# Causal mask of the transposed scores by 26 contraction rows of constant steps

## The chip, the cores and the metric

The kernel runs on one core of a Trainium2 chip. The metric is the device time of one execution in microseconds (us). The engines are named as in the profile: PE is TensorE (PEld its weight loads), DVE VectorE, ACT ScalarE, POOL GpSimd, SP SyncE.

## What is computed

64 images are cut into 196 patches of 16 x 16 with four shifted copies, normalised and projected to 192 numbers; 128 rows of text follow. Over these 324 rows run one attention layer with 12 heads of 16 and one layer of 64 soft experts. The change touches the attention alone:

```python
qkv = xn @ W_attn + b_attn
q, k = rope(q), rope(k)
att = einsum('bhqd,bhkd->bhqk', q, k) / sqrt(hd)
att = where(causal, att, -inf)                  # tril
att = concatenate([sink_col, att], axis=-1)     # one learned logit per head in front
att = softmax(att, axis=-1)[..., 1:]
y = einsum('bhqk,bhkd->bhqd', att, v)
```

## The kernel before

The program has three parts: a preamble that builds weights and constants, a loop over `step(b)` for b from -3 to 64 (embedding, attention and routing of 64 batches, one a step), and a second block with the experts and the last sum. Each engine has its own program. In one step the engines work at several batches: attention of b, routing of b-1, q, k, v of b+1 and b+2, embedding of b+2, image loads for b+3. The order on each engine is written out by hand, and semaphores (`Signal`) with a count for each batch carry the dependences.

Queries and keys are held split into three bf16 parts. `qst` and `kst` (two buffers each) stack six products of parts in 96 rows (`SLOTS` x `HD`); three rows carry the sink in the key of column 0 (`SINK_ROW`), three the negated maximum of each query's row (`MAX_ROW`), which makes `STACK` = 102 rows. Rows 102 to 127 are not read. Keys are 325 with the sink, in three tiles of 128 (`KTILES`); the first query that a tile's keys can see is 0, 127 and 255.

PE runs the 12 heads of a step twice. First half, `scores`: queries on the partitions, 99 rows contracted; DVE adds the mask `late` and takes each row's negated maximum (line 996). POOL splits the maxima in three parts, PE transposes them (`maxima`), and ACT sends them into `qst` by DMA (`store_maxima`, line 734), for heads 0 to 5 and 6 to 11. Second half, `scores_t`: keys on the partitions, 102 rows contracted; the mask is added by products of `causal` (-1e30 above the diagonal) with slices of the identity `ident_b`, accumulated over all of a diagonal tile. A head has seven matmuls (lines 491 to 497) into two PSUM banks; heads alternate between two pairs of banks. ACT exponentiates a head in one instruction (`prob`). Between the heads PE does other work in program order: embedding matmuls (line 431) behind heads 0 to 4, the second `maxima` behind head 2, the strips' sums behind head 4, `values` (line 513) behind heads 5, 6, 7, 9, 10, 11, transposes for routing behind heads 6 and 8. Behind the last head come the experts' inputs, the transposes of `xhat` (line 534), the projections and the output.

`scores_t` waits for `max_in` at heads 0 and 6, for DVE's maxima at heads 0 and 1, and from head 2 on for the exponential of the head two before:

```python
if h in (0, NH // 2):
    max_in[h // (NH // 2)].wait(pe, b)
if h < 2:
    max_ready.wait(pe, b, NH - 1 + h)
else:
    exp_ready.wait(pe, b, h - 1)
```

In the preamble DVE sets rows 96 to 127 of `kst[0]`, POOL those of `kst[1]` and of both `qst`. POOL then waits for `slot_sq` from DVE and raises the slot norms to a power (line 1208, `slot_norm`). DVE waits for `slot_norm`, scales the slots (line 935), and then builds `window_w`, the weights of the embedding (lines 940, 945 and 953), which PE's first embedding needs. PE, ACT, DVE and SP wait for `pool_prepared` before the loop.

Of the kernel before, what the change touches and what calls it, by code (L numbers as in the profile page):

```python
# [22 lines left out]
BF16 = mybir.dt.bfloat16  # L23
ACT = mybir.ActivationFunctionType
ALU = mybir.AluOpType
# [11 lines left out]
T = PATCHES + TXT  # L37
# [6 lines left out]
NH = 12  # L44
# [6 lines left out]
SINK_ROW = SLOTS * HD  # L51
MAX_ROW = SINK_ROW + PARTS
STACK = MAX_ROW + PARTS
KEYS = T + 1
KTILES = [(0, 128, 0), (128, 128, 127), (256, KEYS - 256, 255)]
# [7 lines left out]
EXPC = 295  # L63
# [15 lines left out]
def early_fusion_kernel(nc, x, txt, gamma, beta, W, bias, nscale, nbias, Wa, ba, Wproj, bp, sinks, rezero, slots, scale,  # L79
# [7 lines left out]
    with ExitStack() as ctx:  # L87
        def sb(name, shape, dt=F32, c=ctx):
            return c.enter_context(nc.sbuf_tensor(name, shape, dt))

        ps = ctx.enter_context(nc.psum_tensor("ps", [128, 8, 512], F32))
# [3 lines left out]
        with ExitStack() as layers:  # L95
# [8 lines left out]
            ident_b = sb("ident_b", [128, 128], BF16, layers)  # L104
            causal = sb("causal", [128, 128], BF16, layers)
            late = sb("late", [128, KEYS], F32, layers)
# [4 lines left out]
            with ExitStack() as work:  # L111
# [24 lines left out]
                rot = tmp("rot", [128, PACKS, T])  # L136
# [3 lines left out]

                kst = [tmp(f"kst{i}", [128, NH, 3 * 128], BF16) for i in range(2)]
                qst = [tmp(f"qst{i}", [128, NH, T], BF16) for i in range(2)]
                vaug = [tmp(f"vaug{i}", [128, 3, NH, STRIP]) for i in range(2)]
                prob = tmp("prob", [128, 8, 2 * EXPC])
                yraw = tmp("yraw", [128, 3, T])
# [275 lines left out]
                def _(pe):  # L421
# [56 lines left out]
                    def scores_t(b, i, h):  # L478

                        bank = SC + 2 * (h % 2)  # L480
# [3 lines that stand above are left out]
                            max_ready.wait(pe, b, NH - 1 + h)  # L484
                        else:
                            exp_ready.wait(pe, b, h - 1)
                        k0, k1, k2 = (kst[i][0:STACK, h, 128 * k:128 * (k + 1)] for k in range(3))
                        q = qst[i][0:STACK, h]
                        n0 = T - EXPC
                        c1, c2 = n0, n0 + T - KTILES[1][2]  # L490
                        pe.matmul(ps[:, bank, 0:EXPC], k0, q[:, 0:EXPC], start=True, stop=False)  # L491
                        pe.matmul(ps[:, bank, 0:127], causal[:], ident_b[:, 1:128], start=False, stop=True)  # L492
                        pe.matmul(ps[:, bank + 1, 0:n0], k0, q[:, EXPC:T], start=True, stop=True)
                        pe.matmul(ps[:, bank + 1, c1:c2], k1, q[:, KTILES[1][2]:T], start=True, stop=False)  # L494
                        pe.matmul(ps[:, bank + 1, c1:c1 + 128], causal[:], ident_b[:], start=False, stop=True)  # L495
                        pe.matmul(ps[:, bank + 1, c2:EXPC], k2, q[:, KTILES[2][2]:T], start=True, stop=False)  # L496
                        pe.matmul(ps[:, bank + 1, c2:EXPC], causal[:], ident_b[:, 0:EXPC - c2], start=False,  # L497
                                  stop=True).then_inc(st_mm.sem, 1)
# [389 lines left out]
                def _(dve):  # L888
# [8 lines left out]
                    def prepare():  # L897
# [4 lines left out]
                        dve.memset(kst[0][SINK_ROW:128], 1.0)  # L902
# [14 lines left out]
                        dve.memset(kst[0][SINK_ROW:MAX_ROW], 0.0)  # L917
# [200 lines left out]
                def _(pool):  # L1118
# [73 lines left out]

                    def prepare():
# [8 lines left out]
                        pool.memset(kst[1][SINK_ROW:128], 1.0)  # L1202
                        pool.memset(kst[1][0:SINK_ROW, :, KEYS:3 * 128], 0.0)
                        pool.memset(kst[1][0:SINK_ROW, :, 0:1], 0.0)
                        pool.drain()
                        pool.memset(kst[1][SINK_ROW:MAX_ROW], 0.0)
                        pool.wait_ge(slot_sq, 1)
                        pool.tensor_tensor(sn[:], sn[:], half_c[:], ALU.pow).then_inc(slot_norm, 1)
                        for i in range(2):
                            pool.memset(qst[i][SINK_ROW:128], 1.0)  # L1210
# [291 lines left out]
```

## Time and profile before

| | |
|---|---|
| Three runs, us | 2919.38, 2918.28, 2923.62 |
| Median, us | 2919.38 |
| Span of the profiled execution, us | 2920.0 |
| Mean granted clock of PE | 0.968 |
| Busy: PE, PEld | 2694.3 us (92%), 1976.1 us (68%) |
| Busy: DVE, ACT, POOL | 1737.9 us (60%), 1549.9 us (53%), 950.7 us (33%) |

The profiled execution has no time of its own beside its span; the span lies within the runs. Busy time of PE counts matmuls from start to modelled end, and since they are pipelined, a matmul's own length holds much that overlaps the next one. "Idle before" of an instruction is the time its engine had nothing to do ahead of it, and the name behind the arrow is what ended that wait. Weight loads (PEld) run beside the matmuls.

### The profile page before, as it was taken

To read this page: it belongs to the slowest core of one execution; us is meant where nothing else is said; L and a number is where in the kernel's file an instruction comes from. 1 tells how busy PE (TensorE), PEld (TensorE's weight loads), DVE (VectorE), ACT (ScalarE), POOL (GpSimd) and SP (SyncE) were. 2 spreads that over 40 slices of the span, in tenths; PEclk is the share of its full clock that TensorE was granted. 3 is DMA by queue.
4 is the path that set the end of the run, shared out by engine and by line. 5 is a ranking of instruction groups with operands and counts; after the bars stand their busy time and mean duration, and the time that the engine had idled before them with its cause. 6 is when DMAs were issued, how large, how long until landed. Compare 5 with 4: busy or idle time off the path is not lost. (4 is left out here: it accounts for less than half of the span.)

```text
span 2920.0 us, 72392 instructions
## 1 busy us (share of the span) xinstructions
PE 2694.3 (92%) x25078; PEld 1976.1 (68%) x25078; DVE 1737.9 (60%) x7898; ACT 1549.9 (53%) x3185; POOL 950.7 (33%) x1814
## 2 busy tenths in 40 slices
PE   6799999999999999999999999999999998699955
PEld 5577777777777777777777777777777775355522
DVE  7466666666666666666666666666666665211133
ACT  2466666666666666666666666666666654111100
POOL 3333333333333333333333333333333332000000
PEclk8899999999999999999999999999999997699988
DMA  4333333333333333333333333333333321699988
GB/s 108 94 96 93 95 99 99 99 98 98 98 96 98 98 97 98 97 96 97 98 98 97 96 98 94 96 94 96 95 94 95 99 81 40 191 318 319 290 240 286
DMA packets 380043, 355.46 MB, mean 122 GB/s; under 512 B 37820, under 2 KB 345021, under 8 KB 379678
## 3 DMA queue, kind: packets, MB, share of 16 engines
q1 hardware_dynamic: 342310, 292.68, 36.1%
q10 hardware_dynamic: 37368, 58.15, 6.4%
q8 instruction: 201, 3.29, 0.5%
q14 instruction: 164, 1.34, 0.2%
HBM read 194.45 MB, written 40.30 MB: 80 GB/s over the span
## 5 line engine op out<-in xcount | busy, mean ns | idle before, releaser
L996 DVE CUSTOM_DVE_ANT_0 ps<-ps,late 128x325 f32<-128x325 f32 (+2 forms) x2304 | 748.5, 395 | 7.9 <-PE ps L474 4.0
L719 ACT ACTIVATE prob<-ps 128x590 f32<-128x590 f32 x768 | 500.8, 660 | 182.4 <-PE ps L497 168.0
L431 PE MATMUL ps<-window_w,xp 108*98 108x193 f32 x2304 | 497.4, 334 | 0.6 <-DVE window_w L953 0.6
L474 PE MATMUL ps<-kst,qst 99*128 99x325 bf16 (+2 forms) x2304 | 330.8, 253 | 38.3 <-DVE negmax L996 31.4
L431 PEld LDWEIGHTS ps<-window_w,xp 108*98 108x98 f32 x2304 | 335.8, 165 | 3.7 <-issue 1.5
L474 PEld LDWEIGHTS ps<-kst,qst 99*128 99x128 bf16 (+1 forms) x2304 | 199.7, 106 | 184.0 <-DVE negmax L996 136.7
L996 DVE DVE_READ_ACCUMULATOR2_ANT negmax<- 128x1 f32 (+1 forms) x2304 | 317.3, 138 | 0.0
L513 PE MATMUL ps<-prob,vaug 128*32 128x324 f32 (+2 forms) x4608 | 285.6, 340 | 0.0
L672 PE MATMUL ps<-xt,wqk 97*128 97x324 f32 (+1 forms) x768 | 251.9, 451 | 1.7 <-ACT xt L719 1.7
L491 PE MATMUL ps<-qst,kst 102*128 102x295 bf16 x768 | 228.8, 298 | 25.4 <-ACT prob L719 22.4
L1188 POOL TENSOR_TENSOR rot<-by 128x324 f32<-128x324 f32 x64 | 56.4, 881 | 599.4 <-DVE by L1095 599.4
L719 ACT ACTIVATE xp<-xw 108x1764 f32<-108x1764 f32 x64 | 220.8, 3450 | 0.0
L494 PE MATMUL ps<-qst,kst 102*128 102x197 bf16 x768 | 189.6, 247 | 0.0
L491 PEld LDWEIGHTS ps<-qst,kst 102*128 102x128 bf16 x768 | 77.9, 101 | 157.6 <-issue 53.9
L492 PE MATMUL ps<-ident_b,causal 128*128 128x127 bf16 x768 | 171.5, 223 | 0.0
L495 PE MATMUL ps<-ident_b,causal 128*128 128x128 bf16 x768 | 170.4, 222 | 0.0
L672 PEld LDWEIGHTS ps<-xt,wqk 97*128 97x128 f32 (+1 forms) x768 | 133.5, 193 | 43.4 <-issue 3.2
L1084 DVE RECIPROCAL rden<-ps 98x12 f32<-98x12 f32 (+1 forms) x192 | 43.4, 226 | 194.4 <-PE ps L690 194.4
L496 PE MATMUL ps<-qst,kst 102*128 102x69 bf16 x768 | 151.7, 197 | 0.0
L1387 ACT ACTIVATE hidden<-ps 128x768 f32<-128x768 f32 x32 | 26.0, 811 | 235.7 <-PE ps L1320 235.7
L497 PE MATMUL ps<-ident_b,causal 128*128 128x69 bf16 x768 | 150.7, 196 | 0.0
L525 PE MATMUL ps<-wv,xt 97*128 97x192 f32 (+3 forms) x768 | 147.7, 327 | 0.0
(215 smaller groups left out, 5599.1 us busy)
## 6 DMA issues: line engine op xcount, KB each, us to landing
xw<-in_x_dram SPq DMA_DIRECT2D x384, 189.0 KB
qst<-part SPq DMA_DIRECT2D x768, 60.8 KB
w<-in_L_ffn_fc_weight_dram ACTq DMA_DIRECT2D x32, 1152.0 KB, 10.5
kst<-part SPq DMA_DIRECT2D x384, 81.0 KB
w<-in_L_ffn_fc_weight_dram SPq DMA_DIRECT2D x32, 768.0 KB, 8.7
h_held<-h_new SPq DMA_DIRECT2D x64, 288.0 KB, 3.7
kst<-part SPq DMA_DIRECT2D x768, 20.2 KB
w<-in_L_ffn_fc_weight_dram SPq DMA_DIRECT2D x64, 192.0 KB, 10.7
```

Source lines behind the costliest of these rows:

```text
L431: mm = pe.matmul(ps[0:TILE, BK7, half * (D + 1):(half + 1) * (D + 1)], xp[:, q, TILE * half:TILE * (half + 1)], window_w[:, q, :], start=( ...
L474: mm = pe.matmul(ps[0:nq, bk, col:col + keys], qst[i][0:MAX_ROW, h, q0:q0 + nq], kst[i][0:MAX_ROW, h, 0:keys], start=True, stop=True)
L491: pe.matmul(ps[:, bank, 0:EXPC], k0, q[:, 0:EXPC], start=True, stop=False)
L492: pe.matmul(ps[:, bank, 0:127], causal[:], ident_b[:, 1:128], start=False, stop=True)
L494: pe.matmul(ps[:, bank + 1, c1:c2], k1, q[:, KTILES[1][2]:T], start=True, stop=False)
L495: pe.matmul(ps[:, bank + 1, c1:c1 + 128], causal[:], ident_b[:], start=False, stop=True)
L496: pe.matmul(ps[:, bank + 1, c2:EXPC], k2, q[:, KTILES[2][2]:T], start=True, stop=False)
L497: pe.matmul(ps[:, bank + 1, c2:EXPC], causal[:], ident_b[:, 0:EXPC - c2], start=False, stop=True).then_inc(st_mm.sem, 1)
L513: mm = pe.matmul(ps[STRIP * s:STRIP * (s + 1), BK6, q0:T], vaug[i][0:nk, k, h, :], prob[0:nk, h % 8, col:col + T - q0], start=(k == 0), st ...
L672: mm = pe.matmul(ps[:, SC + g, 0:T], wqk[0:k, c, g, :], xt[0:k, c, 1:KEYS], start=(c == 0), stop=(c == 1))
L719: return nc.scalar.activation(out_, in_, f, **kw)
L996: last = dve.tensor_tensor_reduce(out=ps[0:nq, bk, col:col + keys], in0=ps[0:nq, bk, col:col + keys], in1=late[0:nq, gone:gone + keys], sc ...
```

## The change

Rows 102 to 127 of `kst` and `qst`, 26 of them, get constants, built once by POOL in the preamble (`mask_steps`) and copied for all 12 heads into both buffers. Each row stands for a step of three positions in a tile: key rows hold negative powers of two whose exponent rises with the key's position past the row's step and is clipped at both ends, query rows hold a power of two in a band of three positions and zero elsewhere, and their product is large and negative where a key lies past the query. A diagonal tile contracted over 128 rows instead of 102 is so masked in its first 78 columns, and for the rest a product of `causal` with the last 50 columns of the identity stays. Two such products stand in a head, in the first and the second key tile; the third, whose 69 columns lie within the 78, has none. The parts of a tile that need no mask are contracted over 102 rows, as before, and are matmuls of their own, so that a head has eight:

| Matmul | columns | rows |
|---|---|---|
| `k0`, queries 0 to 126 | 127 | 128 |
| mask | 50 | 128 |
| `k0`, queries 127 to 294 | 168 | 102 |
| `k0`, queries 295 to 323 | 29 | 102 |
| `k1`, queries 255 to 323 | 69 | 102 |
| `k1`, queries 127 to 254 | 128 | 128 |
| mask | 50 | 128 |
| `k2`, queries 255 to 323 | 69 | 128 |

Before, the seven had 295, 127 (mask), 29, 197, 128 (mask), 69 and 69 (mask) columns. The preamble's memsets of these rows on DVE and POOL go.

```diff
@@ -21,6 +21,8 @@
 
 F32 = mybir.dt.float32
 BF16 = mybir.dt.bfloat16
+I16 = mybir.dt.int16
+I32 = mybir.dt.int32
 ACT = mybir.ActivationFunctionType
 ALU = mybir.AluOpType
 AX = mybir.AxisListType
@@ -51,6 +53,12 @@
 SINK_ROW = SLOTS * HD
 MAX_ROW = SINK_ROW + PARTS
 STACK = MAX_ROW + PARTS
+MASK_STEP = 3
+STEPPED = MASK_STEP * (128 - STACK)
+RATIO = 50
+KEY_TOP = MASK_STEP * RATIO
+QUERY_TOP = 228
+QUERY_LOW = QUERY_TOP - (MASK_STEP - 1) * RATIO
 KEYS = T + 1
 KTILES = [(0, 128, 0), (128, 128, 127), (256, KEYS - 256, 255)]
 QTILES = [(0, 68), (68, 128), (196, 128)]
@@ -103,6 +111,8 @@
             sink_p = sb("sink_p", [1, PARTS, NH], BF16, layers)
             ident_b = sb("ident_b", [128, 128], BF16, layers)
             causal = sb("causal", [128, 128], BF16, layers)
+            key_steps = sb("key_steps", [128, 3 * 128], BF16, layers)
+            query_steps = sb("query_steps", [128, 3 * 128], BF16, layers)
             late = sb("late", [128, KEYS], F32, layers)
             cos_t = sb("cos_t", [128, 2, T], F32, layers)
             sin_t = sb("sin_t", [128, 2, T], F32, layers)
@@ -484,18 +494,20 @@
                             max_ready.wait(pe, b, NH - 1 + h)
                         else:
                             exp_ready.wait(pe, b, h - 1)
-                        k0, k1, k2 = (kst[i][0:STACK, h, 128 * k:128 * (k + 1)] for k in range(3))
-                        q = qst[i][0:STACK, h]
+                        k0, k1, k2 = (kst[i][:, h, 128 * k:128 * (k + 1)] for k in range(3))
+                        q = qst[i][:, h]
+                        d1, d2 = KTILES[1][2], KTILES[2][2]
+                        late_steps = ident_b[:, STEPPED:128]
                         n0 = T - EXPC
-                        c1, c2 = n0, n0 + T - KTILES[1][2]
-                        pe.matmul(ps[:, bank, 0:EXPC], k0, q[:, 0:EXPC], start=True, stop=False)
-                        pe.matmul(ps[:, bank, 0:127], causal[:], ident_b[:, 1:128], start=False, stop=True)
-                        pe.matmul(ps[:, bank + 1, 0:n0], k0, q[:, EXPC:T], start=True, stop=True)
-                        pe.matmul(ps[:, bank + 1, c1:c2], k1, q[:, KTILES[1][2]:T], start=True, stop=False)
-                        pe.matmul(ps[:, bank + 1, c1:c1 + 128], causal[:], ident_b[:], start=False, stop=True)
-                        pe.matmul(ps[:, bank + 1, c2:EXPC], k2, q[:, KTILES[2][2]:T], start=True, stop=False)
-                        pe.matmul(ps[:, bank + 1, c2:EXPC], causal[:], ident_b[:, 0:EXPC - c2], start=False,
-                                  stop=True).then_inc(st_mm.sem, 1)
+                        c1, c2 = n0, n0 + T - d1
+                        pe.matmul(ps[:, bank, 0:d1], k0, q[:, 0:d1], start=True, stop=False)
+                        pe.matmul(ps[:, bank, STEPPED - 1:d1], causal[:], late_steps, start=False, stop=True)
+                        pe.matmul(ps[:, bank, d1:EXPC], k0[0:STACK], q[0:STACK, d1:EXPC], start=True, stop=True)
+                        pe.matmul(ps[:, bank + 1, 0:n0], k0[0:STACK], q[0:STACK, EXPC:T], start=True, stop=True)
+                        pe.matmul(ps[:, bank + 1, c1 + 128:c2], k1[0:STACK], q[0:STACK, d2:T], start=True, stop=True)
+                        pe.matmul(ps[:, bank + 1, c1:c1 + 128], k1, q[:, d1:d2], start=True, stop=False)
+                        pe.matmul(ps[:, bank + 1, c1 + STEPPED:c1 + 128], causal[:], late_steps, start=False, stop=True)
+                        pe.matmul(ps[:, bank + 1, c2:EXPC], k2, q[:, d2:T], start=True, stop=True).then_inc(st_mm.sem, 1)
 
                     def values(b, i, g, k):
 
@@ -899,7 +911,6 @@
                             dve.memset(spread[n], 0.0).then_inc(cleared, 1)
                         dve.memset(xw[:], 0.0)
                         dve.drain().then_inc(image_cleared, 1)
-                        dve.memset(kst[0][SINK_ROW:128], 1.0)
                         dve.memset(kst[0][0:SINK_ROW, :, KEYS:3 * 128], 0.0)
                         dve.memset(kst[0][0:SINK_ROW, :, 0:1], 0.0)
                         for t in (*vaug, xt, *h_new, mv1, mv2, negmax, zss, stat1):
@@ -914,7 +925,6 @@
                         dve.drain()
                         for i in range(2):
                             dve.memset(vaug[i][:, :, :, HD:HD + 1], 1.0)
-                        dve.memset(kst[0][SINK_ROW:MAX_ROW], 0.0)
                         for j in range(2):
                             dve.memset(kinds[NS * j:NS * (j + 1), 1, 1 - j:NS:2], 0.0)
                         dve.memset(xt[HALF:HALF + 1, 0, 1:KEYS], 1.0)
@@ -1190,6 +1200,42 @@
                             rope_ready.wait(pool, b + 2, 2)
                             pool.tensor_tensor(rot[:, 2], by_cos[:, 2], by_sin[:, 2], ALU.add).then_inc(rot_ready.sem, 1)
 
+                    def mask_steps():
+
+                        low = slice(SINK_ROW, 128)
+                        flat = rot[low].rearrange("p g t -> p (g t)")
+                        place, held_in = flat[:, 0:3 * 128], flat[:, 3 * 128:6 * 128]
+                        spare = yraw[low].rearrange("p g t -> p (g t)")
+                        clipped, above = spare[:, 0:3 * 128], spare[:, 3 * 128:6 * 128]
+                        pool.iota(place.bitcast(I32), [[0, 3], [1, 128]], base=MASK_STEP * (STACK - SINK_ROW),
+                                  channel_multiplier=-MASK_STEP)
+                        pool.drain()
+                        pool.tensor_scalar(held_in, place.bitcast(I32), RATIO * 128.0, 0.0, ALU.mult, ALU.add)
+                        pool.drain()
+                        pool.tensor_scalar(held_in, held_in, KEY_TOP * 128.0, 0.0, ALU.min, ALU.max)
+                        pool.drain()
+                        pool.tensor_scalar(key_steps[low].bitcast(I16), held_in, -32768.0, 0.0, ALU.add, ALU.add)
+                        pool.drain()
+                        pool.tensor_scalar(held_in, place.bitcast(I32), -RATIO * 128.0, QUERY_TOP * 128.0, ALU.mult, ALU.add)
+                        pool.drain()
+                        pool.tensor_scalar(clipped, held_in, QUERY_TOP * 128.0, 1.0, ALU.is_le, ALU.mult)
+                        pool.tensor_scalar(above, held_in, QUERY_LOW * 128.0, 1.0, ALU.is_ge, ALU.mult)
+                        pool.drain()
+                        pool.tensor_tensor(clipped, clipped, above, ALU.mult)
+                        pool.drain()
+                        pool.tensor_tensor(held_in, held_in, clipped, ALU.mult)
+                        pool.drain()
+                        pool.tensor_scalar(query_steps[low].bitcast(I16), held_in, 0.0, 0.0, ALU.add, ALU.add)
+                        pool.drain()
+                        pool.memset(key_steps[SINK_ROW:STACK], 1.0)
+                        pool.memset(query_steps[SINK_ROW:STACK], 1.0)
+                        pool.drain()
+                        pool.memset(key_steps[SINK_ROW:MAX_ROW], 0.0)
+                        pool.drain()
+                        for i in range(2):
+                            pool.tensor_copy(kst[i][low], key_steps[low].unsqueeze(1).broadcast_to((128 - SINK_ROW, NH, 3 * 128)))
+                            pool.tensor_copy(qst[i][low], query_steps[low, 1:T + 1].unsqueeze(1).broadcast_to((128 - SINK_ROW, NH, T)))
+
                     def prepare():
                         pool.memset(h1[:], 0.0)
                         pool.memset(z[:], 0.0)
@@ -1199,15 +1245,11 @@
                         pool.memset(minus, -1.0)
                         pool.memset(half_c[:], 0.5)
                         pool.drain().then_inc(pool_cleared, 1)
-                        pool.memset(kst[1][SINK_ROW:128], 1.0)
+                        mask_steps()
                         pool.memset(kst[1][0:SINK_ROW, :, KEYS:3 * 128], 0.0)
                         pool.memset(kst[1][0:SINK_ROW, :, 0:1], 0.0)
-                        pool.drain()
-                        pool.memset(kst[1][SINK_ROW:MAX_ROW], 0.0)
                         pool.wait_ge(slot_sq, 1)
                         pool.tensor_tensor(sn[:], sn[:], half_c[:], ALU.pow).then_inc(slot_norm, 1)
-                        for i in range(2):
-                            pool.memset(qst[i][SINK_ROW:128], 1.0)
                         pool.memset(yt[HALF:HALF + 1, 0], 1.0)
                         pool.drain().then_inc(pool_prepared, 1)
                         pool.wait_ge(prepared, 1)
```

## Rows read from the trace of the kernel before

**Rows 1.** The page, parts 1 and 2: busy us (share) xinstructions; the granted clock in 40 slices.

```profile
PE 2694.3 (92%) x25078; PEld 1976.1 (68%) x25078; DVE 1737.9 (60%) x7898; ACT 1549.9 (53%) x3185; POOL 950.7 (33%) x1814
...
PEclk8899999999999999999999999999999997699988
```

**Rows 2.** Waits of PE, 400 to 2400 us: total us, times, longest us.

```profile
PE ps L474 <- DVE negmax L996: 20.9, 108, 0.2
PE ps L491 <- ACT prob L719: 18.8, 49, 0.4
PE ps L491 <- DMA qst<-mt: 1.0, 4, 0.4
```

**Rows 3.** Timeline of PE, head 0 and head 2: start us, length us, [idle before <-releaser].

```profile
1308.18 0.29 PE L491 MATMUL ps<-qst,kst 102*128 102x295 bf16 x1
1308.31 0.22 PE L492 MATMUL ps<-ident_b,causal 128*128 128x127 bf16 x1
1308.37 0.18 PE L493 MATMUL ps<-qst,kst 102*128 102x29 bf16 x1
1308.40 0.25 PE L494 MATMUL ps<-qst,kst 102*128 102x197 bf16 x1
1308.48 0.22 PE L495 MATMUL ps<-ident_b,causal 128*128 128x128 bf16 x1
1308.54 0.20 PE L496 MATMUL ps<-qst,kst 102*128 102x69 bf16 x1
1308.58 0.20 PE L497 MATMUL ps<-ident_b,causal 128*128 128x69 bf16 x1
1308.61 0.54 PE L431 MATMUL ps<-window_w,xp 108*98 108x193 f32 x2
...
1310.35 0.30 PE L491 MATMUL ps<-qst,kst 102*128 102x295 bf16 x1 [0.39 <-ACT prob L719]
```

**Rows 4.** Timeline of ACT in the same step.

```profile
1309.13 0.53 ACT L719 ACTIVATE dexp<-ps,dmax 64x324 f32<-64x324 f32 x1 [1.18 <-DVE dmax L1019]
...
1309.65 2.00 ACT L719 ACTIVATE prob<-ps 128x590 f32<-128x590 f32 x3
...
1312.20 0.71 ACTq L734 DMA_DIRECT2D qst<-mt  x1
```

**Rows 5.** Timeline of weight loads: heads 6 and 10, head 6 one step later.

```profile
1314.62 0.10 PEld L491 LDWEIGHTS ps<-qst,kst 102*128 102x128 bf16 x1 [0.53 <-DMA qst<-mt]
1318.75 0.10 PEld L491 LDWEIGHTS ps<-qst,kst 102*128 102x128 bf16 x1 [0.53 <-issue]
...
1351.84 0.10 PEld L491 LDWEIGHTS ps<-qst,kst 102*128 102x128 bf16 x1 [0.58 <-DMA qst<-mt]
```

**Rows 6.** Timelines of DVE and PE in one step; a wait of DVE, 400 to 2400 us.

```profile
426.45 0.96 DVE L1070 TENSOR_SCALAR xhat<-h_new,mv,rstd 98x192 f32<-98x192 f32 x3 [1.01 <-POOL rstd L1121]
...
429.05 0.77 PE L534 MATMUL ps<-ident,xhat 98*96 98x98 f32 x6
...
DVE bn L891 <- DMA h_new<-in_txt_dram: 14.1, 16, 1.7
```

**Rows 7.** Groups of POOL by line, whole span: busy us, mean ns | idle before.

```profile
L1144 POOL TENSOR_TENSOR by<-rot,part 128x648 f32<-128x648 f32 x64 | 90.6, 1416 | 1.3
```

**Rows 8.** Timeline of the preamble, POOL and DVE.

```profile
5.31 3.93 POOL L1202 MEMSET kst<- 32x4608 bf16 x1 [0.15 <-issue]
...
10.18 3.93 POOL L1206 MEMSET kst<- 3x4608 bf16 x1
...
24.17 0.55 POOL L1208 TENSOR_TENSOR sn<-sn,half_c 64x1 f32<-64x1 f32 x1 [10.06 <-DVE sn L924]
...
25.22 3.00 DVE L935 TENSOR_SCALAR lexp<-lexp,sn,scl 64x192 f32<-64x192 f32 x1
...
33.73 6.18 DVE L945 SCALAR_TENSOR_TENSOR window_w<-prob,h,window_w 108x192 f32<-108x192 f32 x18
...
59.51 0.24 POOL L1180 TENSOR_SCALAR rstd<-rstd 98x2 f32<-98x2 f32 x1 [0.18 <-issue]
```

## Prediction

> **What bounds the kernel now.** The page first: TensorE (PE) is busy 92% of the span and its granted clock is full in all of the middle [rows 1]. Busy time of overlapping matmuls says little about who sets the pace, so the waits come next. From 400 to 2400 us, some 54 batches, PE waits some 41 us in all: for VectorE's row maxima in the first half of a step (20.9 us), for ScalarE's exponentials at one place in the second half (18.8 us, 49 times), and 1.0 us for the DMA that brings the maxima into `qst` [rows 2]. So PE sets the pace but for about 0.8 us of a step, and time taken out of PE's stream comes off the step, unless it lies ahead of one of these waits. The third view is PE's own timeline over one head of the transposed scores [rows 3]; a matmul's printed duration (0.18 us for 29 columns) holds its latency, so its price is the distance between starts.
>
> **Price of a head.** Starts in rows 3: 295 columns 0.13 us, 127 columns 0.06, 29 columns 0.03, 197 columns 0.08, 128 columns 0.06, then 69 and 69 columns 0.04 and 0.03; the next engine work starts 0.43 us after the first. Long ones follow 0.417 ns a column, short ones stop near 0.03 us. The new head has eight matmuls: 127 columns (0.06), a mask product of 50 (0.03, between the 29 at 0.03 and the 69 at 0.035), 168 (the 197 less 29 columns, 0.071), 29 (0.03), 69 (0.035), 128 (0.058), 50 (0.03), 69 (0.035): 0.349 us. A head saves 0.083 us, bounds 0.075 and 0.09 by the ends for the 50. Contracting 128 rows instead of 102 costs nothing: the mask products of rows 3 have 128 rows and stand on the same line of columns against time. Nor does a product that accumulates straight onto the one before it: line 497 does so behind line 496, 0.04 us apart.
>
> A rule that speaks against it: the Trainium skill (TensorE: Matmul & The Clock Gate, Back-to-back issue gap) puts a steady stream of weight loads and 128-column matmuls at about 81 ns each. By that the two 50-column products would cost 81 ns each and the head would lose 0.02 us instead of gaining, some 12 us over the ten heads and 64 batches that count below. The trace differs: 127 and 128 columns start 0.06 us apart with a weight load each [rows 3].
>
> **What of it reaches the step.** There are 12 heads in each of 64 batches.
>
> Heads 0 and 1 save nothing. Head 2 waits 0.39 us for ScalarE [rows 3], because its bank comes free with the exponential of head 0, and that follows the dispatch exponential, which itself waited for `dmax` out of the first half [rows 4]. Head 0's scores were long done. What PE saves ahead of it only makes this wait 0.17 us longer. Ten heads are left: 10 x 0.083 x 64 = 53.1 us.
>
> Head 6 waits for the second maxima DMA. ScalarE issues it behind the exponential of head 3 (1312.20 us, rows 4), which moves with head 3's scores. Heads 4 and 5 then save 0.166 us between issue and use while the transfer takes as long as ever. Its slack: the weight load of head 6 is put down to the DMA with 0.53 us idle, yet head 10, with no DMA behind it, has the same 0.53 us [rows 5]; so the transfer usually lands inside that gap and PE loses nothing, and one step later the gap is 0.58, a loss of 0.05. Slack lies between 0 and 0.5 us; the late row puts it near the low end and I take 0.1. Loss 0.07 x 64 = 4.5 us, bounds 0 and 10.6.
>
> The chain to the transposes of `xhat` (last embedding, statistics, GpSimd's powers, VectorE) hangs on head 4. `xhat` is ready at 427.4 and PE takes it at 429.05 [rows 6]: 1.6 us of slack, of which the step takes 0.75. In 16 of 54 steps the text rows come late, by 0.88 us in the mean and 1.7 at worst [rows 6]; SyncE's queue issues them on the step's schedule and doesn't move with PE. Those over 0.9 us, by estimate 7 of 64 at 0.4 us, cost 3 us; bounds 0 and 6.
>
> ScalarE's exponentials have idle ahead of them from head 3 on and don't become the bound: three take 2.00 us [rows 4], 0.67 each, against some 0.74 of PE work in the heads with the least beside them: 0.349 and the two embedding matmuls, 0.54 long less the 0.15 of latency that line 493 shows (0.18 long, 0.03 to the next start) [rows 3].
>
> Loop: 53.1 - 4.5 - 3 = 45.6 us less.
>
> **The preamble pays some back.** GpSimd builds the step rows there instead of clearing memory, from 5.31 us on [rows 8], and only then raises the slot norms to a power, for which VectorE stands in line; behind VectorE's wait lie all the scalings and sums of `window_w`, and behind those the first embedding. In the trace GpSimd idled 10.06 us before that power [rows 8], so a longer preamble first eats that. New work up to it: eight one-input operations of 384 elements (the iota among them), two with two inputs, eleven drains, three short memsets, and four broadcast copies, 2 x (4608 + 3888) = 16,992 elements. The drain is 0.18 us and a tiny operation 0.24 [rows 8]. Per element the trace has a memset, 3.93 us for 4608 (0.85 ns), and a two-input operation, 1.416 us for 648 (1.88 ns) [rows 7, 8]; no copy of size. Small work: 9.7 to 12.9 us, taken 10.5. Copies: 14.5 to 31.9 us, taken at 1.1 ns, nearer the memset since they read only one operand: 18.7 us. Together 29.2 us, bounds 24.2 and 44.8.
>
> The Trainium skill (GPSIMD Engine Reference, Engine selection) calls one-input work roughly line-rate; at one element per 1.2 GHz cycle the copies would take an estimated 14.2 us and the total would be 2876 us. No row here shows a copy of size.
>
> The two memsets that stay take 0.94 us (9.24 to 10.18), the power 0.55: it ends at 5.31 + 29.2 + 0.94 + 0.55 = 36.0 us instead of 24.7, 11.3 late. VectorE gets some back: one scaling took 3.00 us while GpSimd cleared `qst`, and it and the nine of `window_w` lasted from 25.22 to 33.73 [rows 8]; at 0.32 us apiece, as three of nearly the same shape take in rows 6, they need 3.2, which gives 5.3 us back (lower bound nothing). The preamble grows by 6.0 us, bounds 1 and 27. VectorE's removed memsets give nothing: it waits for GpSimd anyway. GpSimd's removed `qst` memsets came after the power and hid behind VectorE's chain; no DMA moves.
>
> **Sum.** The profiled execution has a span of 2920.0 us, inside the runs shown (2918.28 to 2923.62, median 2919.38). 2920.0 - 45.6 + 6.0 = 2880 us.
>
> **Rivals.**
> 1. *The DMA and the text rows eat more.* If slack at head 6 is nothing and the text rows cost 6 us, with the preamble at 27: 2920 - 48 + 10.6 + 6 + 27 = 2916 at the outer end, and 2895 to 2912 for most mixtures. For it: both transfers are already late in some steps. Against: most of the waiting rows show no loss. Chance 0.13.
> 2. *GpSimd's copies are slow, and the kernel ends slower.* The loop's 45.6 us are gone when the mask rows take 69 us, that is copies at 3.4 ns an element; at 4 ns it is 78.5 us and 2930 us in all. For it: no row prices a copy with a repeated operand. Against: the dearest row, with two operands, is at 1.88. Chance 0.04.
> 3. *Weight loads come into the open.* A load is 0.10 us long [rows 5]. If the two 50-column products don't cover the next load and last 0.10 us each, a head loses 0.057 us: +36 us in the loop and 2962 us. Against: 29 columns take 0.03 us with the same kind of load behind them. The skill's 81 ns (above) would end at some 2940 in the same way. Chance 0.03.
> 4. *More of it arrives.* No loss at head 6 and at `xhat`, 0.09 us a head, preamble +1: 2920 - 57.6 + 1 = 2863. Chance 0.12.
> 5. *The preamble and the waits just cancel it,* within 6 us of before. Chance 0.03.
>
> The forecast, 2868 to 2894, has 0.65. From 2862 to 2902 leaves out about 2 in 10, and that is my range. Faster by more than 0.2% (about what the runs can tell from no change): 0.90; within it 0.03; slower 0.07.
>
> **What would show it.** In the profile after: eight matmuls a head whose starts span 0.35 us; the wait of head 2 for ScalarE at 0.55 us instead of 0.39; head 6 starting up to 0.17 us behind the DMA; steps shorter by 0.7 to 0.8 us; `xhat` still ahead of its transposes in most steps; GpSimd's power at 35 us, VectorE waiting for it, and the sums of `window_w` starting some 6 us later than at 33.73. The prediction is wrong if starts in a head still span over 0.40 us, if the step is shorter by less than 0.5 us though heads are, or if the four copies last over 30 us.

## The result and the profile after

The changed kernel took 2873.62 us (median of four runs, 2872.63 to 2879.61) against 2919.97 us (four runs, 2918.28 to 2923.62): a ratio of 0.9843, 95% interval 0.9831 to 0.9856, so it is 1.6% faster. The forecast was 2880 us, range 2862 to 2902. The profiled execution has a span of 2871.0 us and lies in a run of 2872.74 us.

The page after (busy time, share, instructions; granted clock in 40 slices) answers to [rows 1]:

```profile
PE 2629.1 (92%) x25846; PEld 1932.8 (67%) x25846; DVE 1725.2 (60%) x7896; ACT 1536.1 (54%) x3185; POOL 959.3 (33%) x1827
...
PEclk8799999999999999999999999999999997799988
```

768 more matmuls (one for each of 768 heads), yet 65 us less busy time. The share is as before, 92%: it can't tell that anything was gained. The waits of PE from 400 to 2400 us (total us, times, longest us), beside [rows 2]:

```profile
PE ps L503 <- ACT prob L731: 30.9, 56, 0.8
PE ps L484 <- DVE negmax L1006: 23.0, 113, 0.7
PE ps L503 <- DMA qst<-mt: 3.6, 12, 0.8
PE ps L546 <- DVE xhat L1080: 1.7, 4, 0.6
```

The wait for ScalarE rose from 18.8 to 30.9 us, from 0.38 to 0.55 us apiece, and there are seven more of them. The 0.17 us apiece is the time saved in heads 0 and 1, turned into a wait (e3 below). The DMA's row rose from 1.0 to 3.6 us, and `xhat` is a new row with 1.7 us. The timeline of PE over heads 0, 2 and 3 of one step (start us, length us, idle before) answers to [rows 3]:

```profile
1328.14 0.22 PE L503 MATMUL ps<-qst,kst 128*128 128x127 bf16 x1
1328.20 0.18 PE L504 MATMUL ps<-ident_b,causal 128*128 128x50 bf16 x1
1328.23 0.23 PE L505 MATMUL ps<-qst,kst 102*128 102x168 bf16 x1
1328.30 0.18 PE L506 MATMUL ps<-qst,kst 102*128 102x29 bf16 x1
1328.33 0.19 PE L507 MATMUL ps<-qst,kst 102*128 102x69 bf16 x1
1328.36 0.22 PE L508 MATMUL ps<-qst,kst 128*128 128x128 bf16 x1
1328.42 0.19 PE L509 MATMUL ps<-ident_b,causal 128*128 128x50 bf16 x1
1328.44 0.19 PE L510 MATMUL ps<-qst,kst 128*128 128x69 bf16 x1
1328.48 0.54 PE L441 MATMUL ps<-window_w,xp 108*98 108x193 f32 x2
...
1330.30 0.23 PE L503 MATMUL ps<-qst,kst 128*128 128x127 bf16 x1 [0.57 <-ACT prob L731]
...
1331.37 0.23 PE L503 MATMUL ps<-qst,kst 128*128 128x127 bf16 x1
```

Head 0 now spans 0.34 us to the next engine work instead of 0.43; the 50-column products cost 0.03 and 0.02 us, the matmuls over 128 rows stand on the same line of columns against time as those over 102. The wait at head 2 is 0.57 us. The preamble (timelines of POOL, DVE and PE) answers to [rows 8]:

```profile
5.41 0.46 POOL L1210 IOTA rot<- 32x384 int32 x1 [0.26 <-issue]
6.04 0.51 POOL L1213 TENSOR_SCALAR rot<-rot 32x384 f32<-32x384 int32 x1 [0.18 <-issue]
...
7.37 1.53 POOL L1217 TENSOR_SCALAR key_steps<-rot 32x384 int16<-32x384 f32 x1 [0.15 <-issue]
...
9.72 1.51 POOL L1221 TENSOR_SCALAR yraw<-rot 32x384 f32<-32x384 f32 x1 [0.15 <-issue]
...
18.28 4.02 POOL L1236 COPY kst<-key_steps 32x4608 bf16<-32x4608 bf16 x1
22.25 3.42 POOL L1237 COPY qst<-query_steps 32x3888 bf16<-32x3888 bf16 x1
...
33.91 0.57 POOL L1252 TENSOR_TENSOR sn<-sn,half_c 64x1 f32<-64x1 f32 x1
...
34.97 0.37 DVE L945 TENSOR_SCALAR lexp<-lexp,sn,scl 64x192 f32<-64x192 f32 x1
35.27 2.14 DVE L950 TENSOR_SCALAR window_w<-window_w,h 108x192 f32<-108x192 f32 x9
37.50 6.18 DVE L955 SCALAR_TENSOR_TENSOR window_w<-prob,h,window_w 108x192 f32<-108x192 f32 x18
...
47.44 6.06 PE L582 MATMUL ps<-window_w,xhat 108*108 108x192 f32 x18 [10.05 <-DVE window_w L955]
54.11 5.43 PE L441 MATMUL ps<-window_w,xp 108*98 108x193 f32 x16 [0.60 <-DVE window_w L963]
```

GpSimd's mask rows run from 5.3 to 33.0 us, the power follows, and VectorE's sums start at 37.50 instead of 33.73.

**Where the time went.** The residual's addition on VectorE (line 1107 before, 1117 after) runs once in each of the 64 batches, so its starts cut the span into the same parts in every kernel. From before to after: first addition 139.74 to 147.05 us (+7.3); 61 steps of 37.219 and then 36.429 us (-0.790 each, -48.2); the last two steps 78.46 and then 74.36 us (-4.1); from the last addition to the end 431.4 and then 427.4 us (-4.0). Together -49.0, the difference of the spans. The steps of the loop are the change's, and of the first part the 3.8 us by which VectorE's sums start later; its other 3.5 us are taken up in the section on the prediction. The last two parts can't be put down to the change beyond 1.6 us (two more steps at 0.79): kernels with the same code there differ as much among each other (table below).

**Inside a step.** Starts of the first score matmul of each head, in us behind that of head 2, worked out from PE's timeline (50 to 52 steps from 400 to 2280 us, median; for head 6 also mean and least):

| | head 3 | head 5 | head 6 (mean, least) | head 11 |
|---|---|---|---|---|
| before | 1.16 | 3.07 | 4.27 (4.29, 4.26) | 9.41 |
| after | 1.06 | 2.79 | 3.98 (4.03, 3.90) | 8.65 |

Heads 2 to 4 save 0.28 together. At head 6 the mean stands 0.13 above the least, before 0.03: 0.10 of a step is given back there. Means of head 11 are 9.43 and 8.70: 0.73 less over nine heads, with head 11's own 0.09 it makes 0.82, of which the step shows 0.79.

### The profile page after: what moved, and what is told of

Read it like the earlier page. It is cut to its first block and busy times, and to the rows that moved or that the text cites. A ratio compares the mean times of both kernels' runs of the same rounds, so it can differ in the third digit from the quotient of the medians.

```text
span 2871.0 us, 73949 instructions
## 1 busy us (share of the span) xinstructions
PE 2629.1 (92%) x25846; PEld 1932.8 (67%) x25846; DVE 1725.2 (60%) x7896; ACT 1536.1 (54%) x3185; POOL 959.3 (33%) x1827
## 5 line engine op out<-in xcount | busy, mean ns | idle before, releaser
L731 ACT ACTIVATE prob<-ps 128x590 f32<-128x590 f32 x768 | 493.1, 660 | 144.7 <-PE ps L510 140.3
L503 PE MATMUL ps<-qst,kst 128*128 128x127 bf16 x768 | 174.2, 227 | 42.2 <-ACT prob L731 35.9
L503 PEld LDWEIGHTS ps<-qst,kst 128*128 128x128 bf16 x768 | 78.0, 102 | 178.9 <-ACT prob L731 89.8
L505 PE MATMUL ps<-qst,kst 102*128 102x168 bf16 x768 | 181.4, 236 | 0.0
L508 PE MATMUL ps<-qst,kst 128*128 128x128 bf16 x768 | 170.7, 222 | 0.0
L510 PE MATMUL ps<-qst,kst 128*128 128x69 bf16 x768 | 148.7, 194 | 0.0
L504 PE MATMUL ps<-ident_b,causal 128*128 128x50 bf16 x768 | 144.5, 188 | 0.0
```

The costliest lines, as they stand in the source:

```text
L503: pe.matmul(ps[:, bank, 0:d1], k0, q[:, 0:d1], start=True, stop=False)
L505: pe.matmul(ps[:, bank, d1:EXPC], k0[0:STACK], q[0:STACK, d1:EXPC], start=True, stop=True)
L508: pe.matmul(ps[:, bank + 1, c1:c1 + 128], k1, q[:, d1:d2], start=True, stop=False)
L510: pe.matmul(ps[:, bank + 1, c2:EXPC], k2, q[:, d2:T], start=True, stop=True).then_inc(st_mm.sem, 1)
L731: return nc.scalar.activation(out_, in_, f, **kw)
```

## The experiments

All kernels are compared with the kernel before on the same chip (several chips were used; its medians on them lie between 2916 and 2921 us); the ratio's interval is 95%. Parts of the profiled span, cut as above, all in us:

| | first addition | a step (61) | last two steps | last addition to end | span | median |
|---|---|---|---|---|---|---|
| before | 139.74 | 37.219 | 78.46 | 431.4 | 2920.0 | 2919.97 |
| after | 147.05 | 36.429 | 74.36 | 427.4 | 2871.0 | 2873.62 |
| e1 power first | 142.11 | 36.433 | 75.34 | 431.3 | 2871.2 | 2875.0 |
| e1b copies later | 140.92 | 36.477 | 75.05 | 429.0 | 2870.1 | 2871.21 |
| e2 rows alone | 144.80 | 37.217 | 78.06 | 432.8 | 2925.9 | 2923.6 |
| e3 two heads old | 145.61 | 36.407 | 76.23 | 426.3 | 2869.0 | 2872.1 |
| e4 store earlier | 143.52 | 36.511 | 81.03 | 429.0 | 2880.7 | 2879.7 |
| e5 no products | 144.05 | 36.180 | 77.03 | 426.4 | 2854.5 | 2853.56 |
| e6 embedding moved | 144.25 | 36.059 | 75.75 | 429.7 | 2849.3 | 2854.19 |
| e7 three together | 140.07 | 36.220 | 76.83 | 428.5 | 2854.8 | 2859.43 |
| e8 two of three | 141.37 | 36.128 | 74.39 | 434.6 | 2854.1 | 2862.42 |
| e9 text earlier | 141.32 | 36.034 | 75.19 | 428.8 | 2843.4 | 2844.9 |

The column of 61 steps is the one to trust for what a change does to the loop. The last two steps, cut at the additions, run at a granted clock of 0.77 and 0.73 after, 0.76 and 0.68 before, and spread from 74.4 to 81.0; the first addition of kernels with an unchanged preamble (after, e2 to e6) spreads from 143.5 to 147.1.

**e1, the power ahead of the copies.** The four copies move behind the power:

```diff
 mask_steps()            # now without its four copies
-pool.memset(kst[1][0:SINK_ROW, :, KEYS:3 * 128], 0.0)
-pool.memset(kst[1][0:SINK_ROW, :, 0:1], 0.0)
 pool.wait_ge(slot_sq, 1)
 pool.tensor_tensor(sn[:], sn[:], half_c[:], ALU.pow).then_inc(slot_norm, 1)
+for i in range(2):
+    pool.tensor_copy(kst[i][low], key_steps[low]...)
+    pool.tensor_copy(qst[i][low], query_steps[low, 1:T + 1]...)
+pool.memset(kst[1][0:SINK_ROW, :, KEYS:3 * 128], 0.0)
+pool.memset(kst[1][0:SINK_ROW, :, 0:1], 0.0)
```

> The changed kernel with GpSimd's power for the slot norms ahead of the four copies of the step rows. Theory A (the preamble is longer because VectorE waits 17 us for that power): the power ends near 19 us instead of 34.5, the first residual add of the loop falls from 147.0 us to about 140, and the kernel takes some 2867 us. Theory B (the scalings of window_w also stand still while GpSimd moves data, as the one of 3.00 us did in the kernel before): VectorE waits behind the copies instead, the first residual add is at 145 us or later and the kernel takes 2871 to 2874 us. The steps stay at 36.4 us.

The timelines of POOL and DVE in its preamble:

```profile
18.31 0.57 POOL L1247 TENSOR_TENSOR sn<-sn,half_c 64x1 f32<-64x1 f32 x1
18.94 4.02 POOL L1250 COPY kst<-key_steps 32x4608 bf16<-32x4608 bf16 x1
...
19.38 3.70 DVE L945 TENSOR_SCALAR lexp<-lexp,sn,scl 64x192 f32<-64x192 f32 x1
23.00 12.94 DVE L950 TENSOR_SCALAR window_w<-window_w,h 108x192 f32<-108x192 f32 x9
```

The power ends 15.6 us earlier, but the sums that follow start at 36.03 instead of 37.50, only 1.5 us earlier. The scaling that took 0.37 us takes 3.70 and ends with the first copy. The copies end at 33.8, 10.8 us behind the start of the nine scalings; with their own 2.14 us that makes the 12.94. So VectorE's one-input scalings stand still while GpSimd copies, as theory B has it. Putting the copies first, as the change does, costs the sums 1.5 us against this. The first addition comes at 142.1, earlier than B's 145 and later than A's 140: PE's embedding starts 1.5 us earlier (45.98), and its next 16 matmuls take 2.84 us where they took 5.43, at a higher granted clock (see the section on the prediction). The time is 2875.0 us (0.9846, 0.9831 to 0.9861), as after.

**e1b, the copies behind the scalings.** As e1, with a semaphore that the ninth scaling raises and the copies wait for:

```diff
+scaled.then_inc(slots_scaled, 1)      # VectorE, ninth scaling of window_w
+pool.wait_ge(slots_scaled, 1)         # GpSimd, ahead of the copies
```

> As the one with the power first, and the four copies wait until the nine scalings of window_w are through. If B holds, this one is the faster of the two: first residual add at 139 to 141 us, some 2867 us. If A holds the two are alike. If the sums of window_w (two inputs) are held up by the copies as well, it stays near 147 us and 2873 us.

```profile
19.65 2.14 DVE L950 TENSOR_SCALAR window_w<-window_w,h 108x192 f32<-108x192 f32 x9
22.17 19.78 DVE L956 SCALAR_TENSOR_TENSOR window_w<-prob,h,window_w 108x192 f32<-108x192 f32 x18 [0.38 <-DMA prob<-in_L_tok_W_dram]
...
33.42 3.55 POOL L1253 COPY qst<-query_steps 32x3888 bf16<-32x3888 bf16 x1
...
37.10 4.85 DVE L956 SCALAR_TENSOR_TENSOR window_w<-prob,h,window_w 108x192 f32<-108x192 f32 x14
```

The scalings (timelines of DVE and POOL) are back at 2.14 us, and now the 18 sums take 19.78 us instead of 6.18. The trace says by what. Line 956 from 22 to 37 us (shortest, median and longest, in ns):

```profile
L956 DVE SCALAR_TENSOR_TENSOR window_w<-prob,h,window_w x4: 3575/3746/4175, 22.2 to 33.6; 108x192 f32<-108x192 f32 x4
```

Beside the four copies, which end at 36.97, only four sums get through. The other fourteen take the 4.85 us of the row above, 0.35 apiece. The only wait for a weight that the timeline shows is the 0.38 us ahead of the first. So the two-input sums stand still beside the copies as well, and this order only moves the standstill: PE's embedding starts at 45.72 us instead of 47.44. First addition at 140.9, 2871.21 us (0.9838, 0.9816 to 0.9859), where 2867 was expected. Of the 6.1 us by which the first addition comes before that of the changed kernel, 1.7 are there when the embedding starts; the rest arises behind it in code that is the same. The runs' medians don't resolve it.

**e2, the rows without their use.** The old seven matmuls over 102 rows, with the new preamble:

```diff
-pe.matmul(ps[:, bank, 0:d1], k0, q[:, 0:d1], start=True, stop=False)
-...
+pe.matmul(ps[:, bank, 0:EXPC], k0, q[:, 0:EXPC], start=True, stop=False)
+pe.matmul(ps[:, bank, 0:127], causal[:], ident_b[:, 1:128], start=False, stop=True)
+...
```

> The preamble of the changed kernel alone; the heads have their seven matmuls of before, contracted over 102 rows. Theory (the preamble costs the loop's start 7.3 us): first residual add at 147 us, steps of 37.2 us, 2927 us, 7 above the kernel before. Rival (the later start is given back in the loop or in the experts): 2919 to 2921 us.

A step takes 37.217 us, before 37.219: all that the loop gains comes from the matmuls. The first addition is 5.1 us late. The time is 2923.6 us over ten runs, a ratio of 1.0008 (0.9997 to 1.0019): the start's cost is seen in the profile, in the runs' medians it can't be told from nothing.

**e3, heads 0 and 1 as before.** The old matmuls for `h < 2`, the new ones for the rest:

```diff
+if h < 2:
+    ...                # the seven matmuls of before
+    return
```

> The changed kernel, but heads 0 and 1 of each batch with the seven matmuls of before. Theory (what PE saves ahead of head 2 only makes its wait for the exponentials longer): the wait at head 2 goes back from 0.57 to 0.39 us, steps stay at 36.4 us, 2873 to 2875 us. Rival (every head counts): steps 0.18 us longer, 11 us more, 2885 us.

```profile
PE ps L517 <- ACT prob L745: 19.2, 51, 0.4
PE ps L517 <- DMA qst<-mt: 2.5, 9, 0.5
```

A step takes 36.407 us against 36.429, the time is 2872.1 us (0.9845, 0.9822 to 0.9868), and the wait for ScalarE (PE's waits, 400 to 2300 us) is back at 0.38 apiece. Two heads of twelve bring nothing; ten do.

**e4, the second maxima sent one head earlier.**

```diff
-if att and h == 3:
+if att and h == 2:
     store_maxima(b, i, 1)
```

> The changed kernel with ScalarE issuing the second maxima DMA behind the exponential of head 2 instead of head 3. Theory (this transfer has become late by some 0.07 us a step at head 6): it is issued up to 0.5 us earlier, the weight load of head 6 starts behind a gap of 0.53 us in all steps, steps shorter by about 0.07 us, 2869 us. Rival (the transfer isn't on the path): steps of 36.4 us, 2873 us. If the wait for the maxima holds ScalarE up ahead of the exponential of head 3, the step gets longer, 2876 us or more.

No wait of PE for the DMA is left from 400 to 2300 us, and yet a step takes 0.08 us more. The timeline of ACT, e4 first, then after:

```profile
1330.27 0.72 ACTq L746 DMA_DIRECT2D qst<-mt  x1
1331.04 1.92 ACT L731 ACTIVATE prob<-ps 128x590 f32<-128x590 f32 x3 [1.07 <-PE ps L510]
```

```profile
1331.91 0.66 ACT L731 ACTIVATE prob<-ps 128x590 f32<-128x590 f32 x1 [0.40 <-PE ps L510]
1331.97 0.72 ACTq L746 DMA_DIRECT2D qst<-mt  x1
```

Head 2 starts at 1328.76 and 1330.30 in these steps, so the exponential of head 3 (the row of e4's fence behind the DMA) starts 2.28 us behind it instead of 1.61. The issue of 0.72 us on ScalarE's queue now stands ahead of it; head 5, which needs head 3's banks, comes 3.00 us behind head 2 instead of 2.79. 2879.7 us (0.987, 0.9849 to 0.9892); its span is 9.7 us over after's, of which the 61 steps account for 5.0 and the last two, at a granted clock of 0.71 and 0.66, for 6.7 (the start gives 3.5 back, the end takes 1.6).

**e5, no mask products.**

```diff
-pe.matmul(ps[:, bank, STEPPED - 1:d1], causal[:], late_steps, start=False, stop=True)
-pe.matmul(ps[:, bank + 1, c1 + STEPPED:c1 + 128], causal[:], late_steps, start=False, stop=True)
```

> The changed kernel without the two 50-column mask products of a head, so the last columns of two diagonal tiles stay unmasked. Theory (a 50-column product costs 0.03 us of PE, its weight load hidden): a head starts its six matmuls in 0.28 to 0.29 us, ten heads save 0.06 us each, and head 6 waits longer for its DMA: steps shorter by 0.4 to 0.6 us, 2840 to 2848 us. Rival (such a short product costs 0.08 to 0.10 us since its weight load shows): steps shorter by 1.3 us or more, 2790 us or less.

```profile
PE ps L503 <- ACT prob L729: 34.4, 53, 0.7
...
PE ps L503 <- DMA qst<-mt: 6.9, 29, 0.4
PE ps L544 <- DVE xhat L1078: 4.6, 10, 0.6
```

A step is 0.25 us shorter, less than was expected; 2853.56 us (0.9777, 0.9756 to 0.9797). Head 5 starts 0.14 earlier than after (2.65), head 6 at nearly the same median (3.96 against 3.98): the DMA (PE's waits, 400 to 2300 us) now ends the wait there in 29 of some 52 steps, after in 10 of this stretch. The next heads save again (head 11 at 8.39). The two products are worth about 0.05 us a head, and where the DMA stands most of what was saved ahead of it is lost. Had each cost its weight load in the open, a step would have gained 1.3 us or more.

**e6, the wait at head 2 filled.** One embedding matmul moves from behind head 2 to behind head 1:

```diff
 EMBED_AT = [0, 5, 1, 0, 2, 0, 0, 0, 1, 0, 0, 4,
-            1, 1, 1, 1, 1, 0, 0, 0, 0, 0, 0, 0]
+            1, 2, 0, 1, 1, 0, 0, 0, 0, 0, 0, 0]
```

> The changed kernel with the embedding product that stands behind head 2 moved behind head 1, into PE's wait of 0.57 us. Theory (the wait at head 2 is for ScalarE and not for PE's own work): the wait falls to about 0.2 us, steps shorter by 0.25 to 0.35 us, 2851 to 2858 us. Rival (the wait moves to head 3, which needs the exponential of head 1): steps shorter by under 0.1 us, 2868 us or more.

The timeline of PE, heads 2 and 3:

```profile
1314.72 0.23 PE L503 MATMUL ps<-qst,kst 128*128 128x127 bf16 x1 [0.24 <-ACT prob L731]
...
1315.41 0.23 PE L503 MATMUL ps<-qst,kst 128*128 128x127 bf16 x1
```

The wait falls from 0.57 to 0.24 us, head 3 follows 0.69 behind head 2 instead of 1.07, and a step is 0.37 us shorter: the wait, of which 0.39 us stood there before the change [rows 3], can hold other work. Head 2 still starts when ScalarE lets it, and what moved ahead of it is gone behind it. 2854.19 us (0.9782, 0.9743 to 0.982). What comes late next is the text: `xhat` holds PE up 12 times, 5.1 us, and VectorE waits for the text rows in 47 steps, after in 26 of this stretch.

**e7, e1b, e4 and e6 together.**

> Copies later, DMA earlier and the embedding product moved, all three. If each of the three gains stands by itself: first residual add at 140 us, steps 0.35 to 0.4 us shorter than 36.43, 2842 to 2848 us. If they meet at one wait: 2850 us or more.

2859.43 us (0.9795, 0.977 to 0.9821), a step of 36.220, 0.16 longer than e6 alone. The early store of e4 costs more than the DMA's wait that it removes (0.3 us in all is left of that).

**e8, e1b and e6 without the store.**

> Copies later and the embedding product moved, the maxima DMA where the changed kernel has it. Theory (the earlier DMA is what cost the kernel with all three its gain, since its issue stands 0.72 us in front of the exponential of head 3): first residual add at 140 to 142 us, 61 steps of 36.06 us in the mean, head 5 at 2.41 us behind head 2, 2842 to 2850 us. Rival (the two other edits don't add up): steps of 36.2 us or a first add above 143 us, 2855 us or more.

2862.42 us (0.9811, 0.9791 to 0.9831): missed. Head 5 comes at 2.41 behind head 2 (median) and the first addition at 141.4, both as expected: the early store did cost e7 what e4 shows. But a step is 36.128 and not 36.06, 4 us over 61 steps, and the part behind the last addition is 434.6, the longest of all. In the loop (400 to 2300 us) `xhat` holds PE up 13 times, 6.8 us, and VectorE waits for the text rows in 47 steps, 48.4 us (44.1 in e6).

**e9, the text rows issued earlier.** As e8, and SyncE sends the text rows in the midst of the 15 part transfers of `stack`, behind the eighth, instead of behind all of them:

```diff
 for slot in range(SLOTS):
+    if slot == 2 and p == 0 and has(b + 1):
+        load_text(b - 1)
```

> The kernel with copies later and the embedding product moved, and SyncE issues the text rows behind 8 of the 15 part transfers ahead of them instead of behind all 15. Theory (with shorter steps the text rows have become the last thing the transposes of xhat wait for, 47 of 53 steps late by about 1 us): VectorE's wait for them goes, PE's wait for xhat (6.8 us over 52 steps) too, 61 steps at 36.0 us or less in the mean instead of 36.13, 8 us less than without this edit. Rival (it is hidden in the slack of xhat, or the later part transfers now hold up the scores): steps stay at 36.1 us or get longer.

PE's waits from 400 to 2300 us:

```profile
PE ps L490 <- DVE negmax L1013: 20.6, 106, 0.2
PE ps L509 <- ACT prob L737: 12.4, 51, 0.2
PE ps L509 <- DMA qst<-mt: 5.6, 23, 0.4
```

`xhat` is gone from the embedding's transposes, the text rows from VectorE's waits, and a step takes 36.034 us, 0.09 less than in e8; over 61 steps that is 5.7 us, where 8 were expected. 2844.9 us (2838.47 to 2851.06, five runs), a ratio of 0.9745 (0.9724 to 0.9765): the lowest median of the study, though its interval overlaps that of e6. Against e8 the median is 17.5 us lower; the loop explains a third of that. Next in line is the maxima DMA at head 6.

## Why the prediction was right

The time, 2873.6 us, is 6.4 us under the forecast, and the mechanism is the one that it gave. By its steps:

- *Price of a head.* 0.349 us was forecast, saving 0.083. The trace shows 0.34 to 0.35, and the starts of heads 3 to 5 give 0.09 a head. No weight load is in the open: each of a head's eight matmuls has its own, and 29 and 50 columns still start 0.02 to 0.03 us apart. The Trainium skill's 81 ns (TensorE: Matmul & The Clock Gate, Back-to-back issue gap) is not seen here, and the third rival falls with it; e5 shows the same from the other side.
- *Ten heads of twelve.* Shown by e3: two old heads cost nothing. That head 2 waits for ScalarE and not for PE's own work is shown by e6. The wait at head 2 was forecast at 0.55 and is 0.57.
- *The DMA at head 6.* Forecast 4.5 us. The mean start stands 0.10 us a step further above its least than before, 6 us over 64 batches: mis-sized by 2, inside the bounds. Sent one head earlier, the store doesn't cure it: e4 shows that its issue then holds up an exponential which head 5 needs.
- *The text rows and `xhat`.* Forecast 3 us. PE's wait for `xhat` is 1.7 us in 54 batches, though VectorE now waits for the text 26 times instead of 16. The loop as a whole: 45.6 us were forecast; the 61 steps give 48.2 and 63 of them at this rate 49.8. Nearly all of the difference is the 0.09 in place of 0.083.
- *The preamble.* Forecast +6.0, found +7.3 in this execution, +5.1 in e2's and +3.8 to +7.3 over all kernels with this preamble: the right size from terms that were off both ways, and so in part luck. The four copies took 14.9 us (0.88 ns an element) where 18.7 was taken. The Trainium skill's line-rate (GPSIMD Engine Reference, Engine selection) gave an estimated 14.2, which the trace bears out within 5%. The small work took 12.9 us against 10.5, since comparisons and int16 results cost 1.5 us where others of the same shape cost 0.51. The power ended at 34.5 us against 36.0, VectorE's scalings came back as forecast (3.00 to 0.37 us, nine in 2.14), and the sums started 3.8 us late, not 6.0.
- *What the working did not hold.* The other 3.5 us of the start arise behind the sums, most of them (2.9) in PE's first embedding. Its first 34 matmuls take 6.06 + 5.43 us instead of 4.83 + 2.84, at a lower granted clock. The windows from the first start to the last end (stretch us; width, then busy us of PE, PEld, DVE, ACT, POOL; granted clock, DMA share, GB/s), before and then after:

```profile
43.68:51.94 8.26, 7.66 (x34) 6.84 (x34) 5.92 (x20) 4.11 (x4) 0.00 (x0) 0.79 0.26 74
```

```profile
47.44:59.54 12.10, 11.49 (x38) 9.69 (x42) 8.31 (x35) 2.15 (x2) 0.00 (x0) 0.50 0.40 107
```

  The granted clock was 0.79 before and 0.50 after, which is the lower of the two levels all the way. PE had idled 3.21 us ahead of them before and 10.05 us after. But the length of that idle time doesn't decide it. PE's timeline of e5, with the same preamble:

```profile
47.44 6.00 PE L580 MATMUL ps<-window_w,xhat 108*108 108x192 f32 x18 [10.52 <-DVE window_w L953]
54.04 2.84 PE L441 MATMUL ps<-window_w,xp 108*98 108x193 f32 x16 [0.60 <-DVE window_w L961]
```

  Here PE idled 10.52 us, and the clock was back at its full level for the 16 matmuls, which took 2.84 us as before the change. In all six kernels with this preamble the embedding starts at 47.44 or 47.45 us, 3.8 late. Where the 16 matmuls took 2.84 us (e4, e5, e6), the first addition came 3.8 to 4.5 us late; where they took 5.43 or 5.44 (after, e2, e3), 5.1 to 7.3. So the preamble itself costs 3.8 us in every execution seen, less than the forecast's 6.0, and most of what comes on top goes with the low clock. Why the clock rose in time in three of the six is open.

Of the remaining 8.1 us in the last two steps and the experts, 1.6 are the two steps at the loop's rate; the other 6.5 were in no term. Between the twelve kernels of the table these two parts add up to anything from 501.8 to 510.8 us with the same code behind the last step, so the 6.5 can't be put down to the change; why they vary is open. Without them this execution would have ended at 2877.5 us, nearer to the forecast.

Of the rivals, slow copies and open weight loads are refuted by the rows above. The fifth, no gain, is refuted by the time. The fourth, 2863 us, had the head's 0.09 us right but not the free preamble and the free head 6; the first had the right places (head 6, the text, the preamble), at 10.6, 6 and 27 us where some 6, 2 and 7 were found.

## What to carry to other kernels

Count a saving only from the last wait onwards: two heads in twelve saved their share into a wait that was there before, and moving one matmul of other work into that wait was worth 0.37 us a step, nearly half as much as the change itself. Then ask at each transfer what the earlier stream runs into (here the maxima, then the text rows), and look at the issuing queue before moving a transfer: the same step that cured the wait in one place (SyncE, e9) cost more than it cured in the other (ScalarE, e4). Helper data may be cheap in a loop and still sit on the preamble's chain; which engine it keeps from working there matters more than its own length (in e1 and e1b an earlier power gained little, since VectorE then stood still beside the copies).

## What the runs showed of the hardware

- VectorE's one-input scalings stood still while GpSimd copied: one took 3.70 us instead of 0.37, nine 12.94 instead of 2.14 (e1). Its two-input sums did too: four beside the copies took 3.58 to 4.17 us each, the fourteen behind them 4.85 us together (e1b). The Trainium skill (SBUF — State Buffer, SBUF: two separate sides) says that the two engines share a pair of ports as an exclusive lock, which the one that starts first holds for a whole instruction; on VectorE's side it names operations in a two-port mode and, against a GpSimd operation that reads SBUF, those with two SBUF inputs. The trace agrees: one operation of VectorE gets through for each copy, and the 3.70 us scaling ends at 23.08 where the copy ends at 22.96. That the one-input scalings run in such a mode no run here shows. One scaling of before, beside a memset of GpSimd, took 3.00 us [rows 8].
- GpSimd's operations with the same shape, 32 x 384, differ by three: 0.51 us for multiply, add or clip with a float32 result, 1.50 to 1.53 us with a comparison or an int16 result.
- A DMA issue holds ScalarE's queue for 0.72 us, and that is long enough to decide when a bank of scores comes free (e4).
